# Row sums in one reduction, three of eight transfers per chunk as split products, low parts and normalization on GpSimd

## The diff under test

Row sums: one `tensor_reduce` over a pair of quads stands in place of three additions (`tree`). Quads 1, 4 and 6 of each of chunks 1 to 7 of layer 0 are multiplied as split products: ScalarE casts the high part, GpSimd subtracts the low part into one buffer `low0` (in four pieces, and only after TensorE has finished the split quad before), TensorE makes twelve fp32r matmuls in place of four fp32 ones. The low part of x is made on GpSimd during chunk 0. `normed` and `x1_low` of layer 0 go from VectorE to GpSimd. The small degree tiles and the linear result of layer 0 are written to PSUM in place of SBUF. GpSimd's program in layer 0 gets a new order.

```diff
-SPLIT0 = ()
+SPLIT0 = (1, 4, 6)
...
-        tree = sb("tree", [P, 2, QT, HW], F32, only0)
+        low0 = sb("low0", [P, 2, QT, HW], F32R, only0)
...
-        deg, deg_safe, deg_nz, deg_inv, inv = (small[:, k, :] for k in range(5))
+        inv, deg_sb, deg_nz = (small[:, k, :] for k in range(3))
+        deg, deg_safe, deg_inv = (sums[:, 8 * k:8 * k + CT] for k in range(1, 4))
...
-        splits = [quad(0, j, q) for j in range(NC) for q in SPLIT0]
+        splits = [quad(0, j, q) for j in range(1, NC) for q in SPLIT0]
...
# TensorE, aggregate
-                    pe.wait_ge(low_done, split_no[g] + 1)
+                    if l == 1:
+                        pe.wait_ge(low_done, split_no[g] - N_SPLIT0 + 1)
                     for m, t in enumerate(tiles):
                         d = slice(t * D, (t + 1) * D)
-                        mm = pe.matmul(o, x_hi[:, d], low[:, slot(g), :, m, :], start=False, stop=(t == NT - 1))
+                        if l == 0:
+                            pe.wait_ge(low0_done, QT * split_no[g] + m + 1)
+                        lo = low[:, slot(g), :, m, :] if l == 1 else low0[:, :, m, :]
+                        mm = pe.matmul(o, x_hi[:, d], lo, start=False, stop=(t == NT - 1))
...
# ScalarE
             def x1_high(j):
-                act.wait_ge(lin_chain[0], CHAIN01[0] * (j + 1))
+                act.wait_ge(normed0, CT * (j + 1))
                 act.copy(x1_hi[:, CW * j:CW * j + CW], xb[:, CW * j:CW * j + CW]).then_inc(x1_hi_done, 1)
...
# GpSimd
             def norm_root(l, j):
-                pool.wait_ge(lin_chain[l], CHAIN01[l] * (j + 1) - 4)
+                pool.wait_ge(lin_chain[l], CHAIN01[l] * (j + 1) - (0, CT)[l])
                 inverse_root(rstd[:, :], var_e[:, :], mv[:, :, 1], EPS, ALU.add, CT, rstd_pool[l], 2 * j)

-            for j in range(NC + 1):
-                if j < NC:
-                    add_sums(j, (1,))
+            def normed0_rows(j):
+                pool.wait_ge(rstd_pool[0], 2 * (j + 1))
+                for i in range(CT):
+                    m = slice(i * P, (i + 1) * P)
+                    pool.tensor_scalar(xb[:, CW * j + i * P:CW * j + (i + 1) * P], res[:, m], mv[:, i, 0:1],
+                                       rstd[:, i:i + 1], ALU.subtract, ALU.mult).then_inc(normed0, 1)
+
+            def x1_low(j):
+                pool.wait_ge(normed0, CT * (j + 1))
+                pool.wait_ge(x1_hi_done, j + 1)
+                m = slice(CW * j, CW * j + CW)
+                pool.tensor_tensor(x1_lo[:, m], xb[:, m], x1_hi[:, m].bitcast(F32), ALU.subtract).then_inc(x1_lo_done, 1)
+
+            def low0_quad(j, q):
+                g = quad(0, j, q)
+                if g in split_no:
+                    k = split_no[g]
+                    landed(pool, g)
+                    pool.wait_ge(high_done, k + 1)
+                    if k > 0:
+                        pool.wait_ge(quad_mm, splits[k - 1] + 1)
+                    for m in range(QT):
+                        pool.tensor_tensor(low0[:, :, m, :], raw[:, slot(g), :, m, :],
+                                           high[ring(k)][:, :, m, :].bitcast(F32), ALU.subtract).then_inc(low0_done, 1)
...
+            for j in range(NC):
+                low0_quad(j, SPLIT0[0])
+                add_sums(j, (1,))
+                if j == 0:
+                    for g in range(NC):
+                        x0_low(g)
+                else:
+                    norm_root(0, j - 1)
+                    normed0_rows(j - 1)
+                low0_quad(j, SPLIT0[1])
                 if j > 0:
-                    norm_root(0, j - 1)
-                if j < NC:
-                    add_sums(j, (2, 3))
+                    x1_low(j - 1)
+                add_sums(j, (2,))
+                low0_quad(j, SPLIT0[2])
+                add_sums(j, (3,))
+            norm_root(0, NC - 1)
+            normed0_rows(NC - 1)
+            x1_low(NC - 1)
...
# VectorE, row_sums
-                dve.tensor_tensor(tree[:, :, :, :], raw[:, slot(g), :, :, :], raw[:, slot(g) + 1, :, :, :], ALU.add)\
-                    .then_inc(tree_done, 1)
-                dve.wait_ge(tree_done, n + 1)
-                dve.tensor_tensor(tree[:, :, 0:2, :], tree[:, :, 0:2, :], tree[:, :, 2:4, :], ALU.add).then_inc(tree_done, 1)
...
-                dve.tensor_tensor(dst[:, :].rearrange("p (h n) -> p h n", h=2),
-                                  tree[:, :, 0, :], tree[:, :, 1, :], ALU.add).then_inc(tree_done, 1)
+                dve.tensor_reduce(dst[:, :].rearrange("p (h n) -> p h n", h=2),
+                                  raw[:, slot(g):slot(g) + 2, :, :, :].rearrange("p s h m n -> p h n s m"), AX.XY, ALU.add)\
+                    .then_inc(tree_done, 1)
...
                     if k == 2 and j > 0:
                         linear_out(0, j - 1)
-                    if k == 3 and j > 0:
-                        normed(0, j - 1)
-                        x1_low(j - 1)
```

More of the change, by code:

```diff
@@ L265, in graph_layers @@
         low_done = sem("low_done")
+        low0_done = sem("low0_done")
+        normed0 = sem("normed0")
         x0_hi_done = sem("x0_hi_done")
@@ L346, in graph_layers @@
         out_v = a["out"].rearrange("(c i p) d -> c p i d", p=P, i=HT)
-        CHAIN01 = (23, 17)
+        CHAIN01 = (20, 17)
         FIN2 = 6
@@ L407, in quad @@
             return NQD * (NC * l + j) + q
-        splits = [quad(0, j, q) for j in range(NC) for q in SPLIT0]
+        splits = [quad(0, j, q) for j in range(1, NC) for q in SPLIT0]
+        N_SPLIT0 = len(splits)
         splits += [quad(1, j, q) for j in range(NC) for q in range(NQD)]
         split_no = {g: k for k, g in enumerate(splits)}
-        N_SPLIT0 = NC * len(SPLIT0)
-        TREE = 3
+        TREE = 1
         def slot(g):
@@ L423, in ring_before @@
         def ring_before(k):
-            depth = HI0 if k < N_SPLIT0 + HI0 else HI
+            if N_SPLIT0 <= k < N_SPLIT0 + HI0:
+                return splits[max(n for n in range(N_SPLIT0) if ring(n) == ring(k))]
+            depth = HI0 if k < N_SPLIT0 else HI
             if N_SPLIT0 + HI0 <= k < N_SPLIT0 + HI:
@@ L627, in aggregate @@
                         pe.wait_ge(x1_lo_done, q + 1)
-                    if l == 0 and j == 0:
-                        pe.wait_ge(x0_lo_done, q * GROUPS // NQD + 1)
+                    if l == 0 and j == 1:
+                        pe.wait_ge(x0_lo_done, NC)
                     h = high[ring(split_no[g])]
@@ L670, in linear @@
                     if j > 0:
-                        pe.wait_ge(lin_chain[0], CHAIN01[0] * (j - 1) + 2)
+                        pe.wait_ge(lin_chain[0], CHAIN01[0] * (j - 1) + 7)
                     for i in range(CT):
@@ L957, in split_high @@
                         act.wait_ge(part_added, (GROUPS - 1) * NC)
+                        act.wait_ge(quad_mm, NQD * NC)
                     act.copy(high[ring(k)][:, :, :, :], raw[:, slot(g), :, :, :]).then_inc(high_done, 1)
             def x1_high(j):
-                act.wait_ge(lin_chain[0], CHAIN01[0] * (j + 1))
+                act.wait_ge(normed0, CT * (j + 1))
                 act.copy(x1_hi[:, CW * j:CW * j + CW], xb[:, CW * j:CW * j + CW]).then_inc(x1_hi_done, 1)
@@ new lines, in x0_low @@
+            def x0_low(g):
+                m = slice(CW * g, CW * g + CW)
+                pool.wait_ge(x0_hi_done, g * GROUPS // NC + 1)
+                pool.wait_ge(x_loaded[g * GROUPS // NC], 16)
+                pool.tensor_tensor(x0_lo[:, m], xa[:, m], x0_hi[:, m].bitcast(F32), ALU.subtract).then_inc(x0_lo_done, 1)
+            for j in range(NC):
[8 more added lines that the diff above has]
+                low0_quad(j, SPLIT0[1])
+                if j > 0:
+                    x1_low(j - 1)
+                add_sums(j, (2,))
+                low0_quad(j, SPLIT0[2])
+                add_sums(j, (3,))
@@ L1366, in row_sums @@
             def row_sums(j, k):
-                n = TREE * (GROUPS * j + k)
                 g = quad(0, j, 2 * k)
@@ L1371, in row_sums @@
                 landed(dve, g + 1)
-                wait(dve, tree_done, n)
-                dve.tensor_tensor(tree[:, :, :, :], raw[:, slot(g), :, :, :], raw[:, slot(g) + 1, :, :, :], ALU.add)\
-                    .then_inc(tree_done, 1)
-                dve.wait_ge(tree_done, n + 1)
-                dve.tensor_tensor(tree[:, :, 0:2, :], tree[:, :, 0:2, :], tree[:, :, 2:4, :], ALU.add).then_inc(tree_done, 1)
-                dve.wait_ge(tree_done, n + 2)
                 if k == 0:
@@ L1403, in linear_out @@
                     chain.add(dve.tensor_copy(rowsum[:, CT * j:CT * j + CT], sums[:, 0:CT]))
+                    chain.add(dve.tensor_scalar(deg_sb, sums[:, 0:CT], alpha0, keep0, ALU.mult, ALU.add))
                     chain.link(dve.tensor_scalar(deg, sums[:, 0:CT], alpha0, keep0, ALU.mult, ALU.add))
-                    chain.add(dve.scalar_tensor_tensor(deg_safe, deg, 0.0, deg, ALU.is_equal, ALU.add))
```

(19 more changed lines are left out.)

## The computation

```python
# N = 4096 nodes, 128 features; adj is 4096x4096 fp32
def _L0_gnn_ref(t, x, A, alpha, W, b):
    a = alpha[0]
    A_prime = a * A                       # plus (1 - a) on the diagonal
    out_degree = A_prime.sum(axis=1)
    inv_deg = where(out_degree == 0.0, 0.0, 1.0 / out_degree)
    x = inv_deg[:, None] * A_prime @ x
    return relu(x @ W.T + b)
def _L1_gnn_ref(features, adj, kernel, bias):
    return relu(adj @ (features @ kernel) + bias)
...
x = _layernorm(x + _L0_gnn_ref(L0_gnn_t, x, adj, L0_gnn_alpha, L0_gnn_W, L0_gnn_b), axis=-1)
x = _layernorm(x + _L1_gnn_ref(x, adj, L1_gnn_kernel, L1_gnn_bias), axis=-1)
x = _layernorm(x + _L2_gnn_ref(...), axis=-1)   # attention over the graph, cosine scores
x = _layernorm(x + _L3_gnn_ref(...), axis=-1)   # transformer convolution, four heads
```

## Where the time went without the edit

| | |
|---|---|
| time, median of 3 runs | 2012.14 us (2011.51 to 2013.12) |
| time of the profiled execution | 2012.65 us |
| its span | 2010.9 us |
| TensorE busy over the span | 1955.4 us (97%) |
| VectorE busy over the span | 1733.6 us (86%) |
| ScalarE busy over the span | 1485.2 us (74%) |
| GpSimd busy over the span | 1073.1 us (53%) |
| 60 to 220 us (layer 0): busy PE, VectorE, ScalarE, GpSimd | 160.0, 147.3, 7.5, 46.7 us |
| layer 0 | from the start to about 243 us |

### Profiler output for the unedited kernel

The page is one execution under the profiler, slowest core; times in us unless marked ns, Lnnn a source line. Parts: engine busy times, 40 slices in busy tenths (PEclk is TensorE's granted clock), DMA queues, the critical chain, the costliest instruction groups (busy, mean ns, idle before and its releaser), DMA issues.

```text
span 2010.9 us, 39708 instructions
## 1 busy us (share of the span) xinstructions
PE 1955.4 (97%) x14592; PEld 1506.0 (75%) x14592; DVE 1733.6 (86%) x3514; ACT 1485.2 (74%) x2001; POOL 1073.1 (53%) x704
## 2 busy tenths in 40 slices
PE   8999989998999999998899999999999999999997
PEld 3444577877999999997677777777777777777775
DVE  5998888988888888885689999999999989999996
ACT  0000167757878878875399999999999999999996
POOL 1322233234888888888554646555554556555421
PEclk9999989999999999999999999999999999999999
DMA  9888889968888888874723322233232232322300
GB/s 363 326 293 306 299 296 351 352 241 307 295 283 276 294 293 277 286 265 147 236 86 100 89 76 83 70 97 101 64 92 80 80 98 75 93 71 79 101 12 6
DMA packets 120750, 368.94 MB, mean 183 GB/s; under 512 B 10865, under 2 KB 34929, under 8 KB 120561
## 3 DMA queue, kind: packets, MB, share of 16 engines
q1 hardware_dynamic: 119792, 364.31, 54.0%
q0 software_dynamic: 768, 2.10, 0.3%
HBM read 355.88 MB, written 10.49 MB: 182 GB/s over the span
## 4 chain that ended last, share of the span: by engine, by line
PE 83%; DVE 7%; POOL 4%; ACT 2%; issue 2%; DMA 1%; SPq 0%; DVEq 0%; ACTq 0%; POOLq 0%
PE turned L861 23%; PE pair L844 13%; PE sums L878 12%; PE pair L645 10%; PE turned L717 5%; DVE low L1392 4%; PE pair L610 3%; PE pair L611 3%; PE pair L612 3%; PE turned L739 1%; PE sums L734 1%; PE turned L734 1%; PE sums L733 1%; PE sums L739 1%; PE turned L733 1%
## 5 line engine op out<-in xcount | busy, mean ns | idle before, releaser
L861 PE MATMUL turned<-ident,score 128*128 128x128 f32 x4096 | 526.3, 275 | 0.8 <-ACT probt L1137 0.4
L1128 ACT ACTIVATE score<-score,negmax 128x2048 f32<-128x2048 f32 x256 | 513.1, 2007 | 16.7 <-DVE negmax L1647 8.4
L861 PEld LDWEIGHTS turned<-ident,score 128*128 128x128 f32 x4096 | 465.3, 142 | 73.8 <-issue 36.1
L1137 ACT COPY probt<-turned 128x512 f32<-128x512 f32 x704 | 373.0, 594 | 75.6 <-PE turned L861 71.3
L1237 POOL TENSOR_TENSOR mix_lo<-mix,mix_hi 128x512 fp32r<-128x512 f32 x256 | 325.3, 1295 | 83.5 <-ACT mix_hi L1055 83.5
L1634 DVE CUSTOM_DVE_ANT_0 score<-pair,mask 128x1024 f32<-128x1024 f32 x256 | 306.9, 1219 | 29.7 <-PE pair L844 28.6
L1634 DVE CUSTOM_DVE_ANT_0 score<-pair,xb 128x1024 f32<-128x1024 f32 x256 | 307.1, 1219 | 28.3 <-PE pair L844 28.0
L844 PE MATMUL pair<-keys,qs 128*128 128x512 f32 x1024 | 328.4, 429 | 2.5 <-DVE qmax L1634 1.6
L1283 POOL TENSOR_SCALAR mask<-rows 128x1024 bf16<-128x1024 f32 x64 | 232.5, 3633 | 93.3 <-DMA rows<-in_adj_rows 90.2
L1283 POOL TENSOR_SCALAR xb<-rows 128x1024 bf16<-128x1024 f32 x64 | 232.5, 3633 | 72.3 <-DMA rows<-in_adj_rows 69.2
L878 PE MATMUL sums<-probt,xa 128*32 128x256 f32 x4096 | 247.8, 382 | 0.2 <-DVE probt L1642 0.2
(11 more groups left out here) (155 smaller groups left out, 3333.3 us busy)
## 6 DMA issues: line engine op xcount, KB each, us to landing
raw<-in_adj_cols SPq DMA_DIRECT2D x128, 1024.0 KB, 5.2
rows<-in_adj_rows SPq DMA_DIRECT2D x256, 512.0 KB, 4.8
cols<-in_adj_cols SPq DMA_DIRECT2D x128, 512.0 KB, 3.8
qs<-q_dram SPq DMA_DIRECT2D x128, 64.0 KB
q_dram<-q_out SPq DMA_DIRECT2D x8, 512.0 KB, 7.0
rest_in<-rest_dram SPq DMA_DIRECT2D x16, 256.0 KB, 5.8
xa<-in_x SPq DMA_DIRECT2D x4, 512.0 KB, 10.8
keep_xt<-in_x_t SPq DMA_DIRECT2D x8, 256.0 KB, 5.0
```

Of the source, the lines that this page charges most:

```text
L861: mm = pe.transpose(turned[slot][:, m * P:(m + 1) * P], score[s % 2][:, t * P:(t + 1) * P], ident[:, :])
L1128: act.activation(score[s % 2][:, m], score[s % 2][:, m], ACT.Exp, bias=negmax3[:, s % 2:s % 2 + 1], accum_out=den3[:, h, half_, i:i + 1]). ...
L1137: act.copy(probt[:, 4 * q:4 * q + 4, i * P:(i + 1) * P], turned[bank_no[STEPS * jj + s, q] % 3][:, :].rearrange("p (m n) -> p m n", m=4))\
```

## Timing with the edit

The edit cost 5.1% of the run time.

The changed kernel takes 2114.12 us (median of 4 runs, 2112.88 to 2118.67), the kernel before 2011.83 us (4 runs). The ratio is 1.0509, 95% interval [1.0497, 1.0521]: 5.1% slower, 102 us.

What follows compares the result with a forecast made beforehand. TensorE was taken to set layer 0's pace, about 29 us a chunk, but to wait on GpSimd's new order: 7 x (14.8 + 3 - 2.6) = +106 us. The forecast was 2113 us, between 2085 and 2138.

Steps and rivals of the forecast that it cites:

- The main cause: Layer 0, GpSimd: quad 4's low part stands behind chunk j-1's norm root and normalized rows; TensorE waits about 14.8 us a chunk.
- The forecast's own sum: Seven chunks of layer 0, each 14.8 us of waiting plus 3 for clock and quad 6 less 2.6 saved: +106 us.
- The two cost terms of the sum: Per chunk of layer 0: TensorE's wait at quad 4, 14.8 us, and half-speed clock with quad 6's wait, 3 us.
- its gain: TensorE in layer 0: three split quads a chunk take off 2.6 us, 18 us in all.
- the norm root: GpSimd's step between VectorE's aggregates and the normalized rows, ahead of quad 4's low part: put at 4.3 us.
- VectorE's chain up to the aggregates: Layer 0, between TensorE's linear product and GpSimd's norm work, on the path to quad 4: put at 4.4 us.
- The single reductions only relieve VectorE: Row sums of layer 0: single reductions lighten VectorE, which is not the bound; no time entered in the sum.
- The clock and quad 6: Behind quad 4's stall: a few microseconds at clock 0.50, overlapping quad 6's wait of 1.5 to 2 us; 3 us a chunk.
- The split products: TensorE, layer 0: a split quad has twelve records of 0.22 us, 2.6 us, against 3.5 for an fp32 quad.

## Review

### Why the prediction was right, and which of its steps were not

The main cause came out as said, and the time fell in the range: 2113 us forecast, 2114.12 measured. That the two agree to 1 us is luck. The forecast's own sum, 106 us on 2012, gives 2118 us, and nothing in it leads to 2113. The two cost terms of the sum were too large by 4 us a chunk, its gain was 0.5 us a chunk too large, it called the new reductions a relief, and 18 us at the start of layer 0 were missing; these errors nearly cancel.

**The main cause: GpSimd's new order puts the norm chain of chunk j-1 between TensorE's `linear` and the low part of quad 4.** The prediction held that this path makes TensorE wait 14.8 us in each of seven chunks. The trace has it: `linear` at 151.5 us, quad 4 done at 168.6, 12.6 us more than TensorE's own work there. With the norm chain moved behind quad 6's low part, and nothing else, the changed kernel went from 2114.1 to 2061.3 us (ratio to before 1.0244 in place of 1.0509), and no wait for a low piece was longer than 0.8 us, where it had been 9 to 12.5. The same move made on a kernel whose reductions were made short (they read in memory order, and leave the right row sums out) took 2103.4 us to 2033.5, so there the order is worth 70 us. The path was right, its length 2 us too long (19.1 us forecast, 17.1 measured).

**The term that was too long is the norm root.** The prediction took 4.3 us for it, from the kernel before; in the changed kernel it takes 1.45 us, from the aggregates at 158.31 to 159.76. VectorE's chain up to the aggregates made up for 0.7 us of this: they were done 6.8 us behind the start of `linear`, not 6.1, as the chain had to wait for a reduction that ended at 153.95. The two instructions of the norm root in the kernel before:

```profile
145.70 2.26 DVE L1373 TENSOR_TENSOR tree<-raw 128x2048 f32<-128x2048 f32 x1
...
145.87 2.17 POOL L1193 TENSOR_SCALAR var_e<-mv 128x4 f32<-128x4 f32 x1 [8.76 <-DVE mv L1424]
...
147.99 1.22 DVE L1376 TENSOR_TENSOR tree<-tree 128x1024 f32<-128x1024 f32 x1
148.13 1.98 POOL L1195 TENSOR_TENSOR rstd<-var_e,half 128x4 f32<-128x4 f32 x1
```

Before, `var_e` starts at 145.87 beside an addition that ends at 147.96, and ends itself at 148.04: it has waited the addition out. In the changed kernel it runs beside a reduction and takes 0.23 us. So 2.9 of the 4.3 us were VectorE's additions waited out, and the change took those away. With additions put back in place of the reduction this instruction took 1.10 us again, and the kernel 2148.0 us, against 2103.4 with a reduction of nearly the additions' length (4.4 us). The Trainium skill, "SBUF — State Buffer", section "Who interferes with whom", says that a VectorE instruction with two SBUF inputs contends with a GpSimd instruction that reads SBUF, over ports that it calls an exclusive lock, and that `tensor_reduce` on trn2 never contends. The traces agree: 2.17 us beside an addition, 0.23 beside a reduction.

**"The single reductions only relieve VectorE" was wrong.** A reduction took 7.25 us, the additions it replaced 4.5: VectorE got 11 us more to do a chunk, less the 3.7 us of `normed` and `x1_low`, which left it. On the kernel before, with nothing else changed, the reduction alone took the time to 2076.0 us (ratio 1.0313): VectorE was busy 117.0 of 120 us, and a chunk took 36.4 us instead of 29.3. In the changed kernel this costs less because GpSimd's path is longer still and because VectorE does less besides. With the reduction brought to 4.4 us (memory order) and the order left, the kernel took 2103.4 us, 11 less than the changed kernel; with the order moved and the long reduction left, VectorE was busy 119.0 of 120 us and set 34 us a chunk; with both edits the kernel took 2033.5 us. There are two limits, 41 us by GpSimd's order and 34 by VectorE: taking away the lower one changes little, and taking away the higher one uncovers the other.

**Why the reduction is long** is the order in which it reads. It adds elements that lie 1 KB apart; as many elements read in memory order take 4.4 us. That run changed the step and the number of dimensions of the access pattern together, so the step alone is not shown to be the cause. The Trainium skill, "VectorE: DVE Perf Modes", section "The perf-mode tier table", has `tensor_reduce` at 1x, which is one element per cycle, and the page gives the clock as 0.96 GHz: 4096 elements make 4.27 us, an estimate from that page. The 4.4 us agree, the 7.25 us do not follow from the element count. The Trainium skill, "SBUF — State Buffer", in the note on cachelines in section "Door 1: The DMA port swizzle", says that each access that crosses to a new 16-byte line pays a penalty. By that rule a step of 1 KB costs, and the two times agree in direction; that the line is 16 bytes long no run here shows.

**The clock and quad 6** were put at 3 us a chunk; it was 1.1. From 168.6 us to the next `linear` the chunk takes 23.85 us, where the same records at full clock take 22.7 (five fp32 quads of 3.44, two split ones of 2.75). The granted clock was 0.50, the lower level of 1.2 GHz, from 158 us, behind TensorE's going idle at 155.3, until about 171, with TensorE at work without a gap from 168.0. Most of that time TensorE was waiting anyway, so nearly all of the cost fell on quad 5 (4.56 us in the chain of waits, for 3.44). Quad 6 had no wait: its last low piece was done at 175.36, and TensorE came to it at about 175.9. The norm root has no part in that, as it stands ahead of quad 4's low part. With quad 5 at full clock, 1.1 us sooner, TensorE would have waited about 0.6 us there (an estimate from these times), so the two costs overlap, as the prediction said, and only their size was off.

**The split products** take 2.75 us a quad in place of 3.44, 2.1 us a chunk and not 2.6: a record of a split quad takes 0.23 us (twelve from 183.00 to 185.75), and the prediction's 0.22 came from a window of layer 1 divided by its 184 records, of which 20 are short ones of 128 columns.

**Missing: the start.** The first `linear` comes 14.3 us later (66.18 for 51.90), and the sum had nothing for it. A reduction in memory order gives back 6.1 us of it. In the trace GpSimd works on the eight pieces of x's low part (37.0 to 46.9 us), waits until 50.1 for the reduction whose sum stands ahead of chunk 1's quad 1 in its order, and gives that quad its low part only at 51.3 to 56.3 us. TensorE stands idle for it from 49.1 to 52.7 and between the pieces, and at a granted clock of 0.50 (56 to 60 us) needs 9.4 us for the two quads behind it. How the other 8.2 us divide was not tried.

**Missing too: the first step.** From the first `linear` to the second it is 44.4 us against 40.9 in the next ones. There VectorE is in its reductions until 72.1 us, so its chain starts late, and TensorE waits 12.5 us for the first low piece in place of 9.0.

The sum as it should have been: 7 x (12.6 + 1.1 - 2.1) = 81 us, 14.3 at the start and 3.5 in the first step: 99 us, which is what layer 0 lost in the traces. Layers 1 to 3 add 1.2 us.

### What to carry to other kernels

Work given to a slack engine goes into that engine's order: look for the place where something it owes the busy engine soon stands behind something that waits for the busy engine itself; here 53 us hung on five lines of order, and no busy share showed it (in the changed kernel GpSimd was busy 164 of the 280 us from 60 to 340). Price a replaced instruction by its access pattern and not by its element count, and check the engine's whole chunk with it before calling it relief. A duration of a small instruction in the old trace may be another engine's instruction waited out, so look at what ran beside it and whether the change keeps that.

### What the runs showed of the hardware

- A `tensor_reduce` of 128x4096 fp32 elements to 128x512 took 7.25 us with a step of 1 KB between the elements added (8 KB between the two quads), 4.4 us in memory order with fewer dimensions in its access pattern. Three additions over the elements of the first took 4.5 us: the tidy single pass is the slow one here.
- A GpSimd instruction on 128x4 elements took 0.23 us beside a reduction and 2.17 us beside an addition of 2.26 us over two SBUF tiles of 2048 elements. With 25 us of GpSimd work and 18 us of such additions in a chunk, the chunk took 39.1 us, with reductions of like length 30.8.
- The granted clock was still 0.50 while TensorE ran single fp32r matmuls between waits for low pieces (164 to 168 us); those of 512 columns took 0.79 to 0.80 us in the records, against 0.39 to 0.40 at full clock.
